# A fused feed-forward, state-space and feed-forward block: one of four token tiles of C·h moves from VectorE to ScalarE and GpSimd, and the value projection goes from three fp32r products to one float32 product

## What was changed

Of the four token tiles of each state, tiles 0 to 2 are still multiplied by C and added to `xs` by VectorE in one instruction. Tile 3 (`MAIN`) is multiplied by C on ScalarE, out of PSUM into one of four `weighted` buffers, and GpSimd adds it to `xs` three slots later, ahead of the next `dbx`. The value projection is four float32 products instead of twelve fp32r ones per output tile; with it ScalarE's rounding copy and GpSimd's subtraction for the key go. The softplus part has a tile of its own (`positive`) where it shared `relu` with the key. Three pieces of `K1` stand at the start of the loop body instead of the end of the one before, and one group of statistics stands one slot later.

```diff
 WEIGHTS_LOADED = 16 * 11
 AHEAD = 1
 SUM_LATER = 4
+SCALE_LATER = 4
+MAIN = TT - 1
+PARTS = 4
+ADD_LATER = 3
...
-ORDER = (some("K1", 0, 3) + some("R1", 0, 0, 1, 2, 3)
+ORDER = (some("K1", 0, 0, 1, 2, 3) + some("R1", 0, 0, 1, 2, 3)
          + some("T2", 2, 0) + some("V1", 0, 0) + some("T2", 2, 1) + some("V1", 0, 1) + some("T2", 2, 2)
          + some("V1", 0, 2) + some("T2", 2, 3) + some("V1", 0, 3)
          + some("K2", 2, 0, 1, 2, 3)
          + some("R2", 2, 0) + some("Z", 0, 0, 1, 2, 3) + some("R2", 2, 1) + some("P", 0, 0) + some("R2", 2, 2)
          + some("C", 0, 0) + some("D", 0, 0, 1, 2, 3) + some("R2", 2, 3)
          + some("T1", -1, 0) + some("V2", 2, 0) + some("T1", -1, 1) + some("V2", 2, 1)
-         + some("T1", -1, 2) + some("V2", 2, 2) + some("T1", -1, 3) + some("V2", 2, 3)
-         + some("K1", -1, 0, 1, 2))
-
-
-PE_COST = {"T": 0.8, "Z": 0.5, "C": 0.3, "V": 0.25}
-PE_STEPS = {"T": 1, "Z": 1, "K": DG, "R": DG, "V": 3 * DG, "P": DG, "C": 1, "D": 1}
-ACT_STEPS = {"T": 2, "Z": 1, "K": 3, "R": 1, "V": 0, "P": 2, "C": 1, "D": 2}
+         + some("T1", -1, 2) + some("V2", 2, 2) + some("T1", -1, 3) + some("V2", 2, 3))
+
+
+PE_COST = {"T": 0.8, "Z": 0.5, "C": 0.3}
+PE_STEPS = {"T": 1, "Z": 1, "K": DG, "R": DG, "V": DG, "P": DG, "C": 1, "D": 1}
+ACT_STEPS = {"T": 2, "Z": 1, "K": 2, "R": 1, "V": 0, "P": 2, "C": 1, "D": 2}
 
 LATER = dict(T=0, Z=1, K=1, R=1, V=0, P=1, C=0, D=0, mix=1)
 LOGARITHMS = 4
-STATS_SLOT = 9
+STATS_SLOT = 10
...
-        w_v_high = sb("w_v_high", [P, DG, D])
-        w_v_low = sb("w_v_low", [P, DG, D])
+        w_v = sb("w_v", [P, DG, D])
...
-        relu = sb("relu", [P, DG, T])
-        key_high = sb("key_high", [P, DG, T])
-        key_low = sb("key_low", [P, DG, T])
+        key = sb("key", [P, DG, T])
...
         spare = sb("spare", [P, 1])
...
-        rounded = sem("rounded", 2 * DG)
-        key_split = sem("key_split", 2 * DG)
...
+        summed = sem("summed", N * MAIN)
+        scaled = sem("scaled", N)
+        landed = sem("landed", N)
...
-            pool.tensor_scalar(w_v_raw, w_v_raw, 0.25, None, ALU.mult).then_inc(v_scaled, 1)
-            pool.wait_ge(v_high, 1)
-            pool.tensor_tensor(w_v_low[:].bitcast(F32R), w_v_raw, w_v_high[:], ALU.subtract)
+            pool.tensor_scalar(w_v[:], w_v[:], 0.25, None, ALU.mult).then_inc(consts, 1)
...
-
-            def split_key(it, j, which, k):
-
-                pool.wait_ge(rounded, count(it, rounded, DG * ffn_number(KIND[which], j) + k + 1))
-                pool.tensor_tensor(key_low[:, k].bitcast(F32R), relu[:, k], key_high[:, k], ALU.subtract).then_inc(
-                    key_split, 1)
 
...
 
-            def save_state(j, n):
+            def await_weighted(it, j, n):
+
+                if n == 0:
+                    pool.wait_ge(normed[2], count(it, normed[2], TT * (j + 1)))
+                pool.wait_ge(scaled, count(it, scaled, N * j + n + 1))
+
+                if (at := count(it, landed, N * j + n)) is not None:
+                    pool.wait_ge(landed, at)
+
+            def add_weighted(j, n):
+                pool.tensor_tensor(xs[:, j % RING, MAIN], xs[:, j % RING, MAIN], weighted[:, n % PARTS], ALU.add).then_inc(
+                    landed, 1)
+
+            def save_state(it, j, n):
+
+                pool.wait_ge(scanned, count(it, scanned, DG * (N * j + n + 1)))
                 pool.tensor_tensor(state[:, n, :], h[:, n % 2, :, T - 1], ones[:], ALU.mult).then_inc(saved, 1)
 
             def drive(it, j, n):
 
-                if (at := count(it, scanned, DG * (N * j + n - 1))) is not None:
-                    pool.wait_ge(scanned, at)
-                if n >= 2:
-                    save_state(j, n - 2)
-                elif j > 0:
-                    save_state(j - 1, n - 2 + N)
                 if n == 0:
                     pool.wait_ge(u_ready, count(it, u_ready, DG * (j + 1)))
                 if n % BG == 0:
@@ -467,15 +448,26 @@
                 b_n = b_all[:, (n // BG) % 2, n % BG].unsqueeze(1).broadcast_to([P, DG, T])
                 pool.tensor_tensor(dbx[:, n % 2], u[:], b_n, ALU.mult).then_inc(dbx_ready, 1)
 
+            def earlier(it, slot, back):
+
+                j, n = (it.i - 1, slot - back) if slot >= back else (it.i - 2, slot - back + N)
+                return (j, n) if 0 <= j < chunks else None
+
             def body(it):
                 for slot in range(N):
+                    weighed = earlier(it, slot, ADD_LATER)
+                    kept = earlier(it, slot, 2) if it.has(1) else None
+                    if weighed:
+                        await_weighted(it, *weighed)
+                    if kept:
+                        save_state(it, *kept)
+                    if weighed:
+                        add_weighted(*weighed)
                     if it.has(1):
                         drive(it, it.i - 1, slot)
                     for what, k, _, j in it.due(pool_share[slot]):
                         if what[0] == "A":
...
                             add(it, j, what[1], k)
-                        if what[0] == "K":
-                            split_key(it, j, what[1], k)
                         if what[0] == "N":
                             scale_and_shift(it, j, KIND[what[1]])
...
                     act.wait_ge(scanned, at)
                 act.activation(dec[:, unit % 2], dt[:, j % 2, g], ACT.Exp,
                                scale=neg_a[:, g, n:n + 1]).then_inc(dec_ready, 1)
+
+            def scale_column(it, j, unit):
+
+                m, t = unit // TT, unit % TT
+                if m == 0:
+
+                    act.wait_ge(*read_through(it, j, "C", 0))
+                if (at := count(it, landed, N * j + m - PARTS + 1)) is not None:
+                    act.wait_ge(landed, at)
+                act.wait_ge(h_turned, count(it, h_turned, N * TT * j + unit + 1))
+                act.activation(weighted[:, m % PARTS], h_tok[:, unit % 2], ACT.Copy,
+                               scale=bc_tok[:, j % 2, t, N + m:N + m + 1]).then_inc(scaled, 1)
...
-                    if what == "K" and k == 0 and KIND[piece[1]] == 0:
+                    if what == "D" and k == 0:
 
                         if (at := count(it, dt_ready, DG * j)) is not None:
                             act.wait_ge(dt_ready, at)
-                    if what == "D" and k == 0:
-
-                        last = ffn_number(1, j - 2) if j >= 2 else ffn_number(0, j)
-                        act.wait_ge(key_split, count(it, key_split, DG * (last + 1)))
...
-                    act.activation(relu[:, k], src, ACT.Relu).then_inc(free, 1)
-                elif what == "K" and step == 2:
-                    act.wait_ge(squared, count(it, squared, DG * ffn_number(KIND[piece[1]], j) + k + 1))
-                    act.copy(key_high[:, k].bitcast(F32R), relu[:, k]).then_inc(rounded, 1)
+                    act.activation(key[:, k], src, ACT.Relu).then_inc(free, 1)
                 elif what == "K":
 
                     act.wait_ge(*read_through(it, j, piece, k))
-                    act.activation(relu[:, k], relu[:, k], ACT.Square).then_inc(squared, 1)
+                    act.activation(key[:, k], key[:, k], ACT.Square).then_inc(squared, 1)
                 elif what == "R":
 
                     act.activation(gate[:, k], src, ACT.Tanh, scale=0.5).then_inc(free, 1)
...
+                    if phase >= SCALE_LATER and (phase - SCALE_LATER) % TT == MAIN and it.has(1):
+                        scale_column(it, it.i - 1, phase - SCALE_LATER)
+                    if phase < SCALE_LATER and (phase - SCALE_LATER) % TT == MAIN and it.has(2):
+                        scale_column(it, it.i - 2, phase - SCALE_LATER + PHASES)
...
-                if (at := count(it, summed, N * TT * j + unit - TT + 1)) is not None:
+                if (at := count(it, summed, MAIN * (N * j + m - 1) + t + 1)) is not None:
                     dve.wait_ge(summed, at)
...
-                    dve.wait_ge(summed, count(it, summed, N * TT * (j + 1)))
+                    dve.wait_ge(summed, count(it, summed, N * MAIN * (j + 1)))
+
+                    dve.wait_ge(landed, count(it, landed, N * (j + 1)))
                 if step < TT and kind == 2:
 
...
-                    if phase >= SUM_LATER and it.has(1):
+                    if phase >= SUM_LATER and (phase - SUM_LATER) % TT < MAIN and it.has(1):
                         sum_column(it, it.i - 1, phase - SUM_LATER)
-                    if phase < SUM_LATER and it.has(2):
+                    if phase < SUM_LATER and (phase - SUM_LATER) % TT < MAIN and it.has(2):
                         sum_column(it, it.i - 2, phase - SUM_LATER + PHASES)
                     for piece, k, step, j in it.due(dve_share[phase]):
                         if piece[0] == "S":
...
-                if (at := count(it, summed, N * TT * j + unit - 1)) is not None:
+                if t == 1 and (at := count(it, scaled, N * j + m)) is not None:
+                    pe.wait_ge(scaled, at)
```

(60 more changed lines are left out.)

## The computation

```python
x = x + 0.5 * ffn(layernorm(x))      # r = sigmoid(xr @ W_r.T); k = relu(xk @ W_k.T)**2; r * (k @ W_v.T)
                                     # xr, xk mix each token with the one before it by mu_r, mu_k
x = x + ssm(layernorm(x))
x = x + 0.5 * ffn(layernorm(x))

def ssm(z):                          # 16 states n for each of 512 channels d
    dt_r, B, C = split(z @ x_proj_w.T + x_proj_b, [64, 80])
    dt = softplus(dt_r @ dt_proj_w.T + dt_proj_b)
    h[l, d, n] = exp(-dt[l, d] * exp(A_log[d, n])) * h[l - 1, d, n] + dt[l, d] * z[l, d] * B[l, n]
    return sum over n of h[l, d, n] * C[l, n]
```

## The kernel as it stood

| | before |
|---|---|
| median of 3 runs | 4709.05 us (4706.69 to 4709.15) |
| profiled execution | 4708.3 us from its first to its last instruction; no separate time is listed for it |
| VectorE (DVE) busy | 4483.4 us, 95% |
| TensorE (PE) matmuls busy | 4042.5 us, 86% |
| GpSimd (POOL) busy | 3513.1 us, 75% |
| ScalarE (ACT) busy | 2977.6 us, 63% |
| mean granted TensorE clock | 0.964 of full speed |

### Its profile

How to read it: one execution, slowest core, us unless ns; L and a number is a source line. 1 busy time by engine, 2 the same in 40 slices (tenths; PEclk the granted TensorE clock), 3 DMA queues, 4 the chain that set the end, 5 groups by cost and what they waited for, 6 DMA issues and landing times. The chain is left out here.

```text
span 4708.3 us, 62495 instructions
## 1 busy us (share of the span) xinstructions
PE 4042.5 (86%) x17664; PEld 2490.8 (53%) x17664; DVE 4483.4 (95%) x5729; ACT 2977.6 (63%) x4899; POOL 3513.1 (75%) x2188
## 2 busy tenths in 40 slices
PE   5788988988988888988888888988988888988966
PEld 3455555555555555555555555555555555555544
DVE  1899999999999999999999999999999999999995
ACT  3566766656766666766666666666766666766653
POOL 2777787777887787777777777777877777877773
PEclk8799999999999999999999999999999999999978
DMA  1011111111110111110111110111110111110110
GB/s 67 27 41 46 50 50 37 41 50 46 50 50 28 51 50 46 50 51 28 50 46 49 51 46 32 50 46 51 50 46 32 50 46 50 50 46 32 41 41 23
DMA packets 73416, 210.50 MB, mean 45 GB/s; under 512 B 6273, under 2 KB 6529, under 8 KB 72642
## 3 DMA queue, kind: packets, MB, share of 16 engines
q1 hardware_dynamic: 73026, 205.98, 12.5%
HBM read 171.35 MB, written 34.60 MB: 44 GB/s over the span
## 5 line engine op out<-in xcount | busy, mean ns | idle before, releaser
L468 POOL TENSOR_TENSOR dbx<-u,b_all 128x2048 f32<-128x2048 f32 x512 | 2333.4, 4557 | 1.4 <-issue 1.2
L505 ACT ACTIVATE dec<-dt,neg_a 128x512 f32<-128x512 f32 x2048 | 1417.0, 692 | 1407.8 <-DVE h L636 1362.7
L636 DVE TENSOR_TENSOR_SCAN h<-dec,state,dbx 128x512 f32<-128x512 f32 x1536 | 1951.2, 1270 | 25.3 <-POOL state L452 11.1
L737 PEld LDWEIGHTS h_tok<-eye,h 128*128 128x128 f32 x8192 | 1011.6, 144 | 1452.5 <-issue 1147.4
L737 PE MATMUL h_tok<-eye,h 128*128 128x128 f32 x8192 | 1292.9, 282 | 504.3 <-DVE h L636 416.2
L652 DVE SCALAR_TENSOR_TENSOR xs<-h_tok,bc_tok,xs 128x512 f32<-128x512 f32 x2048 | 1484.1, 725 | 27.1 <-PE h_tok L737 24.1
L787 PE MATMUL ring<-mixed,w_k 128*128 128x512 f32 x2048 | 1016.2, 611 | 41.3 <-DVE mixed L686 41.3
L787 PE MATMUL ring<-w_r,mixed 128*128 128x512 f32 x2048 | 996.3, 595 | 0.0
L636 DVE TENSOR_TENSOR_SCAN h<-dec,dbx 128x512 f32<-128x512 f32 x512 | 618.4, 1208 | 14.4 <-ACT dec L505 12.7
L426 POOL TENSOR_TENSOR xs<-xs,gated 128x512 f32<-128x512 f32 x256 | 327.3, 1284 | 331.6 <-DVE gated L700 328.4
L787 PEld LDWEIGHTS ring<-mixed,w_k 128*128 128x128 f32 x2048 | 354.0, 197 | 268.3 <-issue 251.5
(11 more groups left out here) (54 smaller groups left out, 3010.8 us busy)
## 6 DMA issues: line engine op xcount, KB each, us to landing
b_all<-scratch_b SPq DMA_DIRECT2D x256, 512.0 KB, 3.6
xs<-in_x SPq DMA_DIRECT2D x32, 1024.0 KB, 5.5
out_y<-xs SPq DMA_DIRECT2D x32, 1024.0 KB, 5.2
w_k<-in_wk_t SPq DMA_DIRECT2D x1, 1024.0 KB
w_r<-in_wr_t SPq DMA_DIRECT2D x1, 1024.0 KB
h<-in_wv_t SPq DMA_DIRECT2D x1, 1024.0 KB
scratch_b<-bc_t SPq DMA_DIRECT2D x64, 16.0 KB
w_x<-in_xp_t SPq DMA_DIRECT2D x1, 192.0 KB
```

The costliest lines, as they stand in the source:

```text
L468: pool.tensor_tensor(dbx[:, n % 2], u[:], b_n, ALU.mult).then_inc(dbx_ready, 1)
L505: act.activation(dec[:, unit % 2], dt[:, j % 2, g], ACT.Exp, scale=neg_a[:, g, n:n + 1]).then_inc(dec_ready, 1)
L636: dve.tensor_tensor_scan(h[:, n % 2, g], dec[:, unit % 2], dbx[:, n % 2, g], 0.0 if j % PER_BATCH == 0 else state[:, n, g:g + 1], ALU.mult ...
L737: ins = pe.transpose(h_tok[:, unit % 2, g * P:(g + 1) * P], h[:, m % 2, g, t * P:(t + 1) * P], eye[:])
```

## Timing with the edit

The kernel now needs 2.7% more time.

The kernel after takes 4837.6 us (median of 4 runs, 4833.5 to 4842.0) against 4709.1 us: ratio 1.0274, 95% interval 1.0259 to 1.0288. It is about 130 us slower.

The account below looks back on a forecast made before the run. VectorE, busy 95% of the span, was taken to bound the kernel: 512 C·h steps of 0.64 us save 328 us, 190 us are given back in waits, so 138 us off 4709 give 4570 us, range 4430 to 4710.

Parts of the forecast that it names:

- VectorE bounds the kernel: Whole kernel: VectorE is busy 95% of the span; what is left is mostly the ends of the pipeline.
- each C·h step taken away gives 0.64 us: VectorE's scans: of 1.84 us from one scan's start to the next, the C·h step takes 0.64 us.
- 512 such steps save 328 us: VectorE: 16 C·h steps fewer in each of 32 chunks, 328 us; about 4380 us if VectorE stayed full.
- a bit over half, 190 us, is given back: VectorE's shorter phases wait for TensorE's turned tiles or GpSimd where there is little mixing or statistics; 138 us remain.
- GpSimd's added work before each driving term: GpSimd, before each driving term: 1.3 us more to do, and a late driving term stops the scans.
- The way to be slower that was named: GpSimd's net 331 us all as scan stalls, plus TensorE's 50 us: 4760 us; chance of slower 0.15.
- the float32 value tile costs TensorE some 50 us: TensorE's value tile: two runs of 1.9 us replace three of about 1.2, about 0.2 us longer, 256 times.

## Afterwards

### Why the prediction was wrong

The forecast was 4570 us, faster; measured were 4837.6 us, 2.7% slower.

**The main cause is a stall of about 7 us at the end of every chunk, which the forecast didn't contain.** Before a new chunk's first scan, GpSimd has to make its step sizes, its products u and its first driving term, one after the other, from the moment ScalarE's logarithms come. The reordering that goes with the moved column puts the logarithms in phase 59 of 64 where they were in phase 53, and the step sizes in the last slot (the four phases of one state) where they were in the last but one. VectorE's wait for driving terms rose from 9 to 235 us, of which 208 us stand before a chunk's first scan, and in the middle chunks its idle time at the turn from one chunk to the next went from 1.3 to 8.5 us. With GpSimd's step sizes and products u cut to 4 of 512 columns, and nothing else changed, the kernel took 4686 us: 151 us less than after the change and 21 us less than before it. So without this stall a loss becomes a small gain, as far as a kernel that leaves out most of these step sizes and products can show it. The same edit takes 270 us of GpSimd's work away, but load is not what counted: with the weighted additions cut to 4 columns, 553 us less work, only 57 us came back (4780.3 us). Before the change the scans waited 9 us in all for driving terms, so there was no such stall to remove.

Point by point:

- Forecast: VectorE bounds the kernel, and each C·h step taken away gives 0.64 us. This held. From start to start the step still takes 0.64 us after the change (from 2165.52 to 2166.16 in the trace after). VectorE's busy time fell by only 283 us, not 328 us, mostly because an instruction that has to wait no longer overlaps the record of the one before it: VectorE is idle before 657 instructions, where it was before 143, and at 0.08 us of overlap each that is 41 of the 45 us, an estimate.
- Forecast: 512 such steps save 328 us, of which a bit over half, 190 us, is given back, as short waits for TensorE's turned tiles or for GpSimd in stretches with little other work. This is the step that failed. By the measured times all 328 us and another 129 us were given back. VectorE's idle time grew by 414 us (225 to 639 us); 226 us of it are the wait for driving terms, 136 us the waits for TensorE's turned and value tiles. The 190 us came from the engines' loads per chunk; the place of the step-size chain in the loop stood in no term.
- Forecast: GpSimd's added work before each driving term is what may stop the scans. The right engine and buffer, the wrong reason. Its busy time came out as forecast (3815 us, forecast 3844 us). Not the sum over a chunk counts but what stands in order between the logarithms and the first driving term. The phase of the logarithms can be worked out from the order in the diff; the forecast put no price on the turned order.
- The way to be slower that was named, 331 us of added GpSimd work as stalls and 50 us of TensorE, 4760 us in all, was too small and had the wrong mechanism. The loss for driving terms came in some 30 long waits of 6 to 10 us, and not as 1.3 us before each driving term.
- Forecast: the float32 value tile costs TensorE some 50 us, partly hidden. In work it is more than that. The forecast compared the records of four matmuls, 1.9 with 1.2 us, and both run on past the start of the next record. In the trace before, the four float32 records that begin at 2065.49 and the four fp32r ones that begin at 2079.89 are followed by the records that begin at 2067.20 and 2080.91:

```profile
2067.20 0.60 PE L737 MATMUL h_tok<-eye,h 128*128 128x128 f32 x4
...
2080.91 0.62 PE L787 MATMUL ring<-w_v_low,key_high 128*128 128x512 f32 x2
```

So they take 1.71 and 1.02 us from start to start. A value tile is 2 x 1.71 = 3.42 us where it was 3 x 1.02 = 3.06 us, 0.36 us more, 256 times, 92 us of TensorE's time. In the kernel's time, little of it showed where the pieces stayed on the phases of before: the float32 projection alone cost 22 us there (4728.8 us). With the weight of 1 for each of its products in the timetable, as in the change, it cost 149 us alone (4855.7 us), and so it did with fp32r products in the same timetable (4848.1 us): the phases on which the pieces fall made 127 us. In the whole change, where pieces fall on other phases again, fp32r products instead of float32 brought 60 us (4777.3 us). These costs don't add up to the measured difference, because VectorE, TensorE and GpSimd wait for one another in turn.

What was not settled: whether the column in another order would be a gain as a complete kernel. To make the step sizes one slot earlier moved the stall from the last slot to the one before (4852.8 us), and in the old order with additions two slots later GpSimd waited 962 us for ScalarE's tiles (4964.1 us). Neither the new order without the moved column nor the new order with the old weight of the value products was run. The part of single waits in the turned tiles' 120 us wasn't isolated.

### What to carry to other kernels

In a software pipeline in which every engine runs in program order, price a moved piece of work by its place as well as by its length: work out the phase of each link of the chain that crosses the loop's end, before and after, and compare it with the time from there to the first use. A weight in the table that deals out the pieces is part of the change; one number in it was worth 127 us here, about six times the 22 us that the instructions cost for which it stood. Sort the waits of a view by their place in the loop: here 30 of 53 waits for driving terms, 208 of 235 us, stood before the same instruction, a chunk's first scan, and 553 us less work spread over all slots brought only 57 us.

### What the runs showed of the hardware

TensorE's granted clock fell to its lower level while the engine was at work. In the run with the float32 value projection alone (columns: window, its length, busy us and instructions of PE, PEld, DVE, ACT and POOL, granted clock, DMA share, GB/s):

```profile
2410.80:2415.00 4.20, 4.20 (x21) 2.45 (x20) 4.20 (x6) 1.15 (x3) 4.20 (x3) 1.00 0.01 2
2415.00:2418.00 3.00, 1.82 (x8) 0.89 (x7) 2.28 (x3) 2.70 (x5) 0.50 (x1) 1.00 0.48 150
2418.00:2419.40 1.40, 1.40 (x6) 0.87 (x6) 0.49 (x1) 1.40 (x4) 0.83 (x2) 0.79 0.17 66
2419.40:2421.20 1.80, 1.80 (x5) 0.66 (x4) 1.50 (x2) 1.80 (x5) 1.80 (x1) 0.50 0.00 0
```

In the second stretch TensorE was busy for 1.82 of 3.00 us, with one wait of 1.18 us for a bank, at full clock. In the third it was busy throughout and the clock fell; in the fourth the granted clock stood at 0.50, the lower level of 1.2 GHz, with TensorE busy throughout. Two float32 records took 1.92 us there (from 2419.45), where two took 1.02 us before the wait (from 2415.54): 0.90 us more, beside the 1.18 us of the wait. That this wait alone brought the clock down is not shown; a wait of nearly the same length a little earlier was followed by the first stretch, 4.20 us at full clock:

```profile
2410.40 0.65 PE L724 MATMUL h_tok<-eye,h 128*128 128x128 f32 x4 [1.10 <-DVE h L623]
```

The Trainium skill, "Advanced Engine Details and Errata", section Clock Domains, says that the array's clock is gated to 1.2 GHz when idle; the level agrees, and here it was granted to an engine at work.

The Trainium skill, "Trainium Architecture — The Big Picture", section The five engines, in one table, gives GpSimd as 2 times slower than VectorE in streaming elementwise work; the trace agrees roughly, by two different operations: an addition of 128x512 took 1.28 us on GpSimd, where VectorE's multiply-and-add of the same shape took 0.64 us from start to start and 0.73 us by its record.
